# The norm's centre, minus mean times factor, as a GpSimd product

**Profile.** One profiled execution on the slowest core, in us unless ns is written; L12 is line 12 of the kernel. 1 busy time (PEld: TensorE's weight loads), 2 busy tenths in 40 slices (PEclk: granted clock), 3 DMA queues, 4 the chain that ended last, 5 costly groups with the idle time before them and its releaser, 6 DMA issues.

```text
span 3168.7 us, 78187 instructions
## 1 busy us (share of the span) xinstructions
PE 3073.1 (97%) x26980; PEld 2760.4 (87%) x26980; DVE 2314.9 (73%) x4978; ACT 2429.1 (77%) x6218; POOL 1759.8 (56%) x1485
## 2 busy tenths in 40 slices
PE   4899999999999999999999999999999999999996
PEld 3789889889889889889889889889889889889885
DVE  5677777777777777777777777777777777777763
ACT  2677787787787787787787787787787787787774
POOL 1455565565565565565565565565565565565553
PEclk7999999999999999999999999999999999999998
DMA  5000100100100100100100100100100100100100
GB/s 135 28 25 24 33 26 23 33 26 23 33 26 23 33 26 23 33 26 23 33 26 23 33 26 23 33 26 23 33 26 23 33 26 23 33 26 23 33 12 14
DMA packets 108072, 93.55 MB, mean 30 GB/s; under 512 B 19072, under 2 KB 107264, under 8 KB 108032
## 3 DMA queue, kind: packets, MB, share of 16 engines
q1 hardware_dynamic: 108032, 93.01, 9.8%
HBM read 76.17 MB, written 16.78 MB: 29 GB/s over the span
## 4 chain that ended last, share of the span: by engine, by line
PE 73%; issue 10%; POOL 8%; ACT 4%; DVE 3%; SPq 1%; POOLq 1%; DMA 0%; DVEq 0%; ACTq 0%
PE ps_f L257 8%; PE ps_f L258 7%; PE ps_f L259 7%; PE ps L257 5%; PE ps L258 5%; PE ps L259 5%; PE ps L422 4%; PE ps_ao L442 4%; PE ps_ao L485 4%; PE ps L432 4%; PE ps_g L257 3%; POOL res L962 3%; PE ps_g L258 3%; PE ps_g L259 3%; POOL norm L962 3%
## 5 line engine op out<-in xcount | busy, mean ns | idle before, releaser
L970 POOL TENSOR_TENSOR hid_lo<-hid_full,hid_hi 128x512 fp32r<-128x512 f32 x512 | 764.9, 1494 | 533.6 <-ACT hid_hi L599 522.8
L257 PE MATMUL ps_f<-down_w_hi,hid_hi 128*128 128x256 f32 x2048 | 589.2, 288 | 2.1 <-POOL hid_lo L970 1.9
L258 PE MATMUL ps_f<-down_w_lo,hid_hi 128*128 128x256 f32 x2048 | 572.8, 280 | 0.0
L259 PE MATMUL ps_f<-down_w_hi,hid_lo 128*128 128x256 f32 x2048 | 572.2, 279 | 0.0
L822 DVE TENSOR_REDUCE s_least<-ps 128x4 f32<-128x1024 f32 x256 | 310.8, 1214 | 295.2 <-PE ps L422 295.2
L614 ACT ACTIVATE prob<-ps,s_least 128x256 f32<-128x256 f32 x1024 | 470.6, 497 | 4.9 <-DVE s_least L822 3.8
L953 POOL TENSOR_TENSOR rstd<-vareps,neg_half 128x2 f32<-128x2 f32 x256 | 178.4, 697 | 462.0 <-DVE vareps L770 462.0
L831 DVE SCALAR_TENSOR_TENSOR masked<-adj_in,prob 128x1024 f32<-128x1024 int32 x256 | 386.6, 1530 | 40.1 <-ACT prob L622 40.1
L257 PEld LDWEIGHTS ps_f<-down_w_hi,hid_hi 128*128 128x128 f32 x2048 | 385.8, 188 | 32.0 <-issue 25.0
L258 PEld LDWEIGHTS ps_f<-down_w_lo,hid_hi 128*128 128x128 f32 x2048 | 386.6, 189 | 2.3
L259 PEld LDWEIGHTS ps_f<-down_w_hi,hid_lo 128*128 128x128 f32 x2048 | 386.8, 189 | 0.0
(11 more groups left out here) (157 smaller groups left out, 9377.0 us busy)
## 6 DMA issues: line engine op xcount, KB each, us to landing
adj_in<-adj_keys SPq DMA_DIRECT2D x128, 256.0 KB, 2.8
xT_in<-x_features SPq DMA_DIRECT2D x64, 256.0 KB, 2.7
norm<-x_nodes SPq DMA_DIRECT2D x64, 256.0 KB, 2.7
out_nodes<-norm SPq DMA_DIRECT2D x64, 256.0 KB, 2.1
raw_up<-L_w_ff SPq DMA_DIRECT2D x1, 1024.0 KB, 5.2
raw_down<-L_w_ff SPq DMA_DIRECT2D x1, 1024.0 KB, 7.9
raw_v<-L_Wv SPq DMA_DIRECT2D x4, 256.0 KB, 7.8
raw_up<-L_W SPq DMA_DIRECT2D x1, 1024.0 KB, 9.2
```

Of the source, the lines that this page charges most:

```text
L257: nc.tensor.matmul(ps_out, left[0], right[0], start=first, stop=False)
L258: nc.tensor.matmul(ps_out, left[0], right[1], start=False, stop=False)
L259: return nc.tensor.matmul(ps_out, left[1], right[0], start=False, stop=last)
L970: pool.tensor_tensor(hid[1][:, 2 * m:2 * m + 2, :], hid_full[:, 2 * m:2 * m + 2, :], value(hid[0][:, 2 * m:2 * m + 2, :]), ALU.subtract).t ...
```

**Old kernel.**

| what | us |
|---|---|
| median of three runs | 3175.42 (3172.79 to 3175.61) |
| the profiled execution | 3170.61, span 3168.7 |
| TensorE busy | 3073.1 (97%) |
| ScalarE busy | 2429.1 (77%) |
| VectorE busy | 2314.9 (73%) |
| GpSimd busy | 1759.8 (56%) |
| one graph of the loop, between equal events of two graphs | about 48.6 |
| VectorE waiting ahead of centre for rstd (130 times) | 93.1 |
| one reduce of line 770, median | 0.157 |
| one power (line 953), median | 0.700 |

**Reference program.**

```python
def _layernorm(x, g, b):
    mu = jnp.mean(x, axis=-1, keepdims=True)
    var = jnp.var(x, axis=-1, keepdims=True)
    return (x - mu) * jax.lax.rsqrt(var + EPS) * g + b

# layer 0: two graph attentions, then a ReLU feed-forward
h = _gat(x, adj, W1, a1, Fout)
h = _gat(h, adj, W2, a2, W2.shape[1])
h = _layernorm(residual + h, g_ln1, b_ln1)                       # norm 0
ff = jnp.matmul(jax.nn.relu(jnp.matmul(h, w_ff1) + b_ff1), w_ff2) + b_ff2
x = _layernorm(residual2 + ff, g_ln2, b_ln2)                     # norm 1
# layer 1: 8 heads, values masked by edge type, then a GELU feed-forward
x = _ln(src + attn_out, g1, beta1)                               # norm 2
ff = jax.nn.gelu(x @ W1 + b1, approximate=False) @ W2 + b2
return _ln(x + ff, g2, beta2)                                    # norm 3
```

**Modification.** The mean's sign is turned on VectorE right behind the variance, by a reduce over one column with negate, into a new tile, below. GpSimd multiplies below by rstd right behind the power, after waits on its own rstd and on below. dve_norm_end and its four places in VectorE's order are gone.

```diff
@@ dve_norm
             dve.tensor_reduce(vareps[n][:], meanvar[n][:, :, 1:3], AX.X, ALU.add).then_inc(ve_set[n].sem, 1)
-
-        def dve_norm_end(dve, g, n):
-            dve.wait_ge(*rstd_set[n](g, 1))
-            dve.scalar_tensor_tensor(out=centre[n][:].unsqueeze(2), in0=meanvar[n][:, :, 0:1], scalar=-1.0,
-                                     in1=rstd[n][:].unsqueeze(2), op0=ALU.mult, op1=ALU.mult).then_inc(centre_set[n].sem, 1)
+            dve.tensor_reduce(below[n][:], meanvar[n][:, :, 0:1], AX.X, ALU.add, negate=True).then_inc(below_set[n].sem, 1)
@@ dve_body
-            if ff1:
-                dve_norm_end(dve, d, 2)
...
-            if ff0:
-                dve_norm_end(dve, a, 1)
             if gat:
                 dve_gat_split(dve, c, 1)
...
                 dve_norm(dve, c, 0)
-                dve_norm_end(dve, c, 0)
...
-            if ff1:
-                dve_norm_end(dve, d, 3)
@@ pool_rstd
             pool.tensor_tensor(rstd[n][:], vareps[n][:], neg_half[:], ALU.pow).then_inc(rstd_set[n].sem, 1)
+            pool.wait_ge(*rstd_set[n](g, 1))
+            pool.wait_ge(*below_set[n](g, 1))
+            pool.tensor_tensor(centre[n][:], below[n][:], rstd[n][:], ALU.mult).then_inc(centre_set[n].sem, 1)
```

More of the change, by code:

```diff
@@ L138, in adj_seq_kernel @@
         rstd = [sb(f"rstd{n}", [P, C]) for n in range(4)]
+        below = [sb(f"below{n}", [P, C]) for n in range(4)]
         hT = [pair(f"hT{n}", [P, C, N]) for n in range(3)]
@@ L177, in adj_seq_kernel @@
         ve_set = [event(f"ve_set{n}", 1) for n in range(4)]
+        below_set = [event(f"below_set{n}", 1) for n in range(4)]
         centre_set = [event(f"centre_set{n}", 1) for n in range(4)]
```

**After the run.** About level: a run takes 0.16% less time than it did.

With the change the kernel takes 3167.94 us (median of 22 runs, 3164.36 at the least), beside 3173.81 us before (22 runs). The ratio is 0.9984, 95% interval 0.9978 to 0.9991: 0.16% faster, some 5 to 6 us. One run of each kernel, with a time far above the others, is left out of the ratio. The profiled execution took 3167.80 us with a span of 3165.8 us.

The account below looks back on a forecast made before the run. TensorE was taken to bound the steady loop, stalling at norm 1's transposes. 64 graphs times 0.15 us gave a 10 us gain, less some for held-up products: 3168 us, range 3156 to 3192.

Parts of the forecast that it names:

- a gain of over 0.2%: Whole kernel: faster by over 0.2% was given chance 0.44, within 0.2% 0.27, slower by over 0.2% 0.29.
- Where TensorE stalls: Norm 1's transposes wait for ScalarE's normalisation: weight loads idle 45.9 us over 64 graphs, 0.7 us each.
- The size of the saving: Norm 1, power's end to ScalarE's start: 0.2 to 0.25 us instead of 0.41, so 0.15 to 0.2 us less.
- products that are held up: Norm 1's product on GpSimd: some unstated amount taken off the 10 us gain for graphs in which it is held up.
- the wide copy on GpSimd: Norm 1's centre on VectorE: takes 0.33 us instead of 0.16, apparently because GpSimd's copy, started at 1509.73, holds the operands' path.
- The feared way to a slower kernel: Split of the attention: freed VectorE arrives about 1509.75 as the power ends; scalings may hold the product. Slower by over 0.2%: 0.29.
- behind both: Norm 1's product stands behind two scalings of 0.3 us; ScalarE starts 0.3 us later than before, making 3195 us.
- behind one, nothing changes: Norm 1's product stands behind only one VectorE scaling of 0.3 us; the time then stays as before.
- The added reduce: VectorE's queue: costs under 0.1 us, delaying value copies and sums ahead of norm 1's stall; the 0.7 us absorbs it.
- The other norms: The three norms besides norm 1: ScalarE comes to the normalisation late anyway, so nothing is gained there.
- The length of a graph: Steady loop: about 48.6 us a graph, with TensorE busy almost throughout.

**Why the prediction was right.**

**The main cause.** The kernel is 0.16% faster because ScalarE starts norm 1's normalisation 0.31 us after GpSimd's power ends instead of 0.41, while TensorE waits for it in every graph of the loop. The graph time in the loop fell from 47.55 to 47.47 us. With the product on GpSimd for norms 0, 2 and 3 alone, nothing was gained (3175.99 us against 3172.88, ratio 1.0007); with VectorE made to wait as long as before, the gain stayed (3169.48 against 3174.95 us, ratio 0.9981).

**The forecast time**, 3168 us, was met (3167.94 us), though by sizes that were wrong and made up for each other, as told below: that it fits so closely is luck. The chances were less well placed: 0.44 went to a gain of over 0.2%, and 0.16% was measured, which had 0.27.

**Where TensorE stalls.** The forecast took norm 1's transposes for the one place where the change could act, with 0.7 us a graph of waiting weight loads (45.9 us over 64). That was so. Their wait is 41.9 us over 62 after, and 35.6 over 64 in the kernel with the shortest handoff (0.23 us). The wait is no measure of the handoff, though: it was 34.4 us over 62 with VectorE's waits kept, where the handoff was 0.31 us as with the change.

**The size of the saving was mis-sized.** It was forecast as 0.15 to 0.2 us a graph and came to 0.10 in the handoff, 0.08 in the graph time. The product was priced from a fill of two columns (0.10 us); with two operands it took 0.19, and 0.08 us lie between the power's end and its start. The loop gained 4.9 us by that, not the 10 forecast. The forecast total still fits, for three reasons. It had taken some 2 us off for products that are held up, and in the loop of the changed kernel none was held. The kernel before turned out at 3173.81 us over 22 runs, not 3175.42. And the last graph's handoff fell by 1.3 us, which the forecast hadn't seen.

**Why the centre took 0.33 us on VectorE.** The forecast said "apparently" the wide copy on GpSimd. It is shown: with the copy made to wait for the centre, and nothing else changed, the centre took 0.16 us, the handoff 0.23, and the kernel 3163.05 us (ratio 0.9966). That is twice the gain of the change. The Trainium skill, page "SBUF — State Buffer", section "SBUF: two separate sides", says that VectorE and GpSimd share a port pair which the operation that starts first holds to its end while the other blocks, and that against a GpSimd operation that reads SBUF this takes in a VectorE operation with two SBUF inputs. The trace of the kernel before agrees in the order: the centre started 0.09 us behind the copy (1509.82 against 1509.73) and ended 0.02 us behind the copy's end (1510.15 against 1510.13). It did not need its own 0.16 us again after that.

**The feared way to a slower kernel** was that VectorE, freed, would reach its two scalings just as the power ends, and that the product would stand behind one of them (nothing changes) or behind both (0.3 us more than before). With the change VectorE reached them 0.17 us before the power's end (1510.82 against 1510.99), not the 0.03 of the forecast, since a gap in its queue closed too. Nothing was held up: the product took its usual 0.19 us and the scalings 0.62. With norm 1 alone on GpSimd the tie did come. In nearly every second graph the first scaling started just as the power ended; the product then took 0.33 us and the handoff 0.44, beside 0.40 in the kernel before. In most of the others the scaling started 0.10 us earlier, with 0.23 and 0.34 us. Both times the product ended 0.06 us behind the first scaling. So "behind one, nothing changes" was priced about right: where it strikes, the 0.10 us gained are gone and 0.03 more are lost. Behind both was seen in no graph of that loop. Its price of 3195 us had stood above the forecast's own range, which ended at 3192.

By the same page of the Trainium skill, if the scalings are among the VectorE operations that take the port pair, the engine that starts second would block until the first is done. The traces agree in part. The held product ended 0.06 us behind the first scaling. But with the change the second scaling started 0.02 us behind the product (1511.09 against 1511.07) and took 0.35 us, as long as the first; there no block is seen, and the measurement decides.

**The added reduce** (0.15 us long, 0.07 in VectorE's queue) was forecast to be absorbed. The graph time fell by 0.083 us and the handoff by 0.090, so at most 0.01 us a graph is left for it. No run takes the reduce out by itself. **The other norms** were forecast to bring nothing, and with them alone the kernel was not faster. **The length of a graph** was given as 48.6 us; the traces say 47.55. No term of the sum used it.

**What was overlooked.** The power itself started 1.0 us after its variance was there, in both kernels, because GpSimd was still at norm 2's shift. That is ten times what the change took out of the same path. No run here moves the power ahead, so what it would bring is not shown.

**What to carry to other kernels.**

When a tiny operation on the critical path takes twice its usual time, look at what the neighbour engine started in the same tenth of a microsecond before moving the operation: here one wait, which kept a copy from slipping in, was worth 11 us, and moving the operation 6. Price a handoff by the row of the same kind of operation, two operands for two operands (0.19 us here, where the fill took 0.10), and add the gap that a wait on the engine's own semaphore leaves (0.08 us here). An effect of 0.1 us a graph is found again in the loop's graph time, which the traces give to 0.01 us, more surely than in medians that spread over 7 us.

**What was not expected of the hardware.**

With one further product on GpSimd ahead of norm 1's normalisation, TensorE ran the same matmuls slightly faster, at a granted clock of 1.00 throughout: 0.117 us apart with the handoff at 0.58 us, 0.120 with it at 0.31 in the changed kernel. From the transposes of norm 1 to those of norm 2 that made 35.36 us against 35.56. So with the product made twice the kernel took 3174.90 us, as much as before the change, though the handoff was 0.18 us longer than there. With the product made four times (handoff 1.49 us, 3226.61 us) there was no more of it: the stretch took 35.41 us, and 0.91 us more of handoff cost 0.93 us a graph. It does not follow the length of the handoff: in the kernel before, with 0.41 us, the stretch took 35.53 us. What causes the give-back no run here shows; the further products also shift VectorE's and GpSimd's work against TensorE's, and that was not tested apart.
